# Attention's static order shifted by a few places, and Q and K loaded in three transfers a side

**Profile.** The page is one execution under the profiler, slowest core; times in us unless marked ns, Lnnn a source line. Parts: engine busy times, 40 slices in busy tenths (PEclk is TensorE's granted clock), DMA queues, the critical chain, the costliest instruction groups (busy, mean ns, idle before and its releaser), DMA issues.

```text
span 1871.8 us, 35636 instructions
## 1 busy us (share of the span) xinstructions
PE 1603.9 (86%) x13082; PEld 909.7 (49%) x13082; DVE 1223.2 (65%) x3014; ACT 1406.9 (75%) x1460; POOL 758.9 (41%) x362
## 2 busy tenths in 40 slices
PE   7999958888998898889889988987898879889993
PEld 4656533334443444344444434443444444379992
DVE  6867666735866685778578676857785767642234
ACT  2655457989898898989988997989899879961220
POOL 2252533443534444453445344444434464630003
PEclk9999978979997998899799978988997999899997
DMA  4699960156033605420560335054205601177783
GB/s 162 195 248 236 282 197 25 66 93 102 13 58 71 121 6 94 75 63 2 93 125 13 57 53 111 13 94 76 62 2 94 133 30 67 69 256 284 293 301 98
DMA packets 64066, 207.45 MB, mean 111 GB/s; under 512 B 15688, under 2 KB 25160, under 8 KB 50624
## 3 DMA queue, kind: packets, MB, share of 16 engines
q1 hardware_dynamic: 56608, 179.18, 39.3%
q0 software_dynamic: 7296, 26.09, 4.5%
HBM read 143.98 MB, written 61.24 MB: 110 GB/s over the span
## 4 chain that ended last, share of the span: by engine, by line
PE 38%; issue 14%; ACT 14%; DVE 8%; POOL 6%; DMA 1%; ACTq 0%; DVEq 0%; POOLq 0%
PE a_o L1228 7%; PE a_s L1213 6%; PE a_s L735 4%; PE a_s L747 4%; PE a_w L1273 4%; ACT a_PT L1410 4%; POOL a_R L1498 3%; ACT a_R L1419 3%; PE a_w L1285 3%; PE a_w L1241 3%; ACT a_Z L1428 2%; ACT a_R L1437 2%; PE a_w L1317 2%; PE a_w L1256 2%; DVE a_Z L1615 2%
## 5 line engine op out<-in xcount | busy, mean ns | idle before, releaser
L1410 ACT ACTIVATE a_PT<-a_s 128x1024 f32<-128x1024 f32 (+3 forms) x576 | 455.5, 806 | 141.1 <-PE a_s L1216 88.7
L1501 POOL TENSOR_TENSOR a_Z<-a_Z,a_R 128x2182 f32<-128x2182 f32 x64 | 290.6, 4541 | 350.1 <-ACT a_R L1422 335.0
L1213 PE MATMUL a_s<-Q,K 96*128 96x512 bf16 (+7 forms) x1152 | 341.7, 361 | 57.1 <-ACT a_PT L1410 33.7
L1498 POOL TENSOR_TENSOR a_R<-a_Z 128x2182 f32<-128x2182 f32 x64 | 256.6, 4010 | 321.5 <-DVE a_Z L1615 313.6
L1623 DVE TENSOR_REDUCE a_mx<-a_w 128x1 f32<-128x512 f32 (+2 forms) x576 | 307.2, 551 | 30.0 <-PE a_w L1244 17.8
L1615 DVE TENSOR_SCALAR_CACHE_REDUCE a_Z<-a_w 128x512 f32<-128x512 f32 (+7 forms) x384 | 203.0, 532 | 151.3 <-PE a_w L1259 68.2
L1228 PE MATMUL a_o<-a_PT,a_V 128*32 128x512 f32 (+3 forms) x1536 | 185.3, 559 | 38.1 <-ACT a_PT L1410 37.5
L1241 PE MATMUL a_w<-K,Q 96*128 96x512 bf16 (+2 forms) x576 | 189.4, 333 | 16.1 <-DVE a_PTh L1669 4.9
L1213 PEld LDWEIGHTS a_s<-Q,K 99*128 99x128 bf16 (+1 forms) x1152 | 110.5, 103 | 181.0 <-issue 89.5
L1669 DVE COPY a_PTh<-a_w 128x512 f32<-128x512 f32 (+1 forms) x256 | 156.7, 618 | 51.2 <-PE a_w L1273 49.0
L1273 PE MATMUL a_w<-ident,a_R 128*128 128x128 f32 (+1 forms) x1152 | 182.2, 285 | 5.7 <-DVEq L1645 2.6
(11 more groups left out here) (170 smaller groups left out, 2582.0 us busy)
## 6 DMA issues: line engine op xcount, KB each, us to landing
qk_parts<-pm SPq DMA_DIRECT2D x128, 192.0 KB, 3.4
Q<-qk_parts SPq DMA_DIRECT2D x192, 128.0 KB, 5.9
K<-qk_parts SPq DMA_DIRECT2D x192, 128.0 KB, 8.0
Q<-in_w SPq DMA_DIRECT2D x23, 1024.0 KB, 5.0
K<-in_w SPq DMA_DIRECT2D x23, 1024.0 KB, 7.1
v_rows<-p_vt SPq DMA_DIRECT2D x8, 2048.0 KB, 9.7
a_V<-v_rows SPq DMA_DIRECT2D x24, 512.0 KB, 11.4
xm<-in_xt SPq DMA_DIRECT2D x8, 1024.0 KB, 10.2
```

The costliest lines, as they stand in the source:

```text
L1213: m = pe.matmul(sB[x % 2][:, i, 0:w], Kb[0:r, slot_of(b, h), P * j:P * j + P], Qb[0:r, slot_of(b, h), t0:t0 + w], start=True, stop=not diag)
L1410: act.activation(PT[:, u % 2, 2 * k:2 * k + 2, 0:w], sB[x % 2][:, :, 0:w], ACT.Exp, scale=scale_of(GROUPS[g][2 * k])).then_inc(prob.sem, 1)
L1498: pool.tensor_tensor(r, z, z, ALU.mult).then_inc(z_sq.sem, 1)
L1501: pool.tensor_tensor(z, z, r, ALU.add).then_inc(z_sum.sem, 1)
```

**Starting point.**

| | before |
|---|---|
| median of 3 runs | 1867.06 us (1867.05 to 1871.69) |
| profiled execution, its own time | 1873.37 us |
| its span | 1871.8 us |
| PE busy | 1603.9 us, 86% |
| ACT busy | 1406.9 us, 75% |
| DVE busy | 1223.2 us, 65% |
| POOL busy | 758.9 us, 41% |

**Task.**

```python
# x: (8, 1024, 256); H = 16 heads of HD = 16: 6 dot-product, 4 hyperbolic, 6 cosine
q, k, v = split(x @ qkv_w.T); q, k = rotary(q), rotary(k)
def _sdpa(q, k, v, scale):                       # heads 0-5, and 10-15 on normalized q and k
    return softmax(q @ k.T * scale + causal) @ v
def _hyp_attn(q, k, v, curv):                    # heads 6-9
    inner = q @ k.T - tq * tk.T                  # tq = sqrt(1/curv + |q|^2), tk the same
    arg = maximum(-curv * inner, 1 + 1e-7)
    dis = sqrt(1 / curv) * arccosh(arg)
    return softmax(1 / (1e-6 + dis) + causal) @ v
x = layernorm(x + attention(x) @ proj_w.T + proj_b)
x = layernorm(x + experts(x))                    # 8 experts, top 2; reaches the first 1,024 tokens only
```

**Patch.** Two things. The order of parts in the 96 rows changes from six pairs written out to three groups: q's part 0 with k's parts 0, 1, 2; q's part 1 with k's 0, 1; q's part 2 with k's 0. Each group is one transfer a side, where q's part is read n times by a broadcast. Inside a group a row is dimension times n plus part. Second, in the list of places: READY moves for units 3 and 5, SPREAD (over how many places the arguments are spread) for units 0 and 7, two of the four hyperbolic exponentials of every unit, and a few single items.

```diff
-QPART = (0, 0, 1, 0, 2, 1)
-KPART = (0, 1, 0, 2, 0, 1)
-NPAIR = len(QPART)
+PAIRS = ((3, 0), (2, 1), (1, 2))
+NPAIR = sum(n for n, _ in PAIRS)
...
-    for qk, buf, order in ((0, Qb, QPART), (1, Kb, KPART)):
-        for r, part in enumerate(order):
-            src = qk_parts[b:b + 1, qk, part, 2 * BR * block:2 * BR * (block + 1), :]
-            found.append((g, buf, r * HD, (r + 1) * HD, (s0, s0 + 4, src.rearrange("o (d h) t -> d (o h) t", d=HD))))
...
+    for qk, buf in enumerate((Qb, Kb)):
+        r, t = 0, KR
+        for n, part in PAIRS:
+            src = qk_parts[b:b + 1, qk, :, 2 * BR * block:2 * BR * (block + 1), :]
+            src = src.rearrange("o s (d h) t -> d (o s) h t", d=HD)
+
+            src = src[:, part:part + 1].to_broadcast([HD, n, *src.shape[2:]]) if qk == 0 else src[:, 0:n]
+            found.append((g, buf, r, r + n * HD, (s0, s0 + 4, src)))
+            r += n * HD
...
-        READY = (17, 35, 49, 67, 87, 99, 118, 134)
-        SPREAD = (6, 3, 2, 2, 3, 1, 2, 1)
+        READY = (17, 35, 49, 68, 87, 98, 118, 134)
+        SPREAD = (5, 3, 2, 2, 3, 1, 2, 2)
...
-            for k, at in enumerate((22, 24, 27, 28)):
+            for k, at in enumerate((22, 25, 26, 28)):
                 put(ready + at, ("hyp_exp", n, k))
...
-        SUMS = {0: 119, 1: 123, 2: 147, 5: 149, 6: 149, 7: 163, 3: 178, 4: 179}
-        ROWS, PROJECT, STATISTICS = (40, 48, 55, 62, 73, 83, 90, 98), (42, 53, 56, 66, 81, 87, 95, 100), (49, 54, 65, 74, 84, 90, 96, 103)
+        SUMS = {0: 119, 1: 125, 2: 149, 5: 149, 6: 149, 7: 163, 3: 178, 4: 179}
+        ROWS, PROJECT, STATISTICS = (40, 48, 55, 62, 72, 83, 90, 98), (42, 53, 56, 66, 81, 86, 95, 100), (49, 55, 65, 74, 84, 93, 96, 103)
```

More of the change, by code:

```diff
@@ L626, in head_loads @@
         found.append((g, Kb, KR, KR + 3, (slot_of(b, N_DOT - 2), slot_of(b, N_DOT - 1) + 1, ones)))
-    for qk, buf, order in ((0, Qb, QPART), (1, Kb, KPART)):
-        for r, part in enumerate(order):
-            src = qk_parts[b:b + 1, qk, part, 2 * BR * block:2 * BR * (block + 1), :]
-            found.append((g, buf, r * HD, (r + 1) * HD, (s0, s0 + 4, src.rearrange("o (d h) t -> d (o h) t", d=HD))))
[L631 to L634, removed]
+    for qk, buf in enumerate((Qb, Kb)):
[6 more added lines that the diff above has]
+            r += n * HD
+            if g == 3:
+                for i in range(n):
+                    found.append((g, buf, t, t + 1, (s0, s0 + 4, t_parts[b:b + 1, part if qk == 0 else i,
+                                                                         qk * N_HYP:(qk + 1) * N_HYP, :])))
+                    t += 1
     return found
@@ L984, in attend @@
             put(STATISTICS[k], ("statistics", 0, n, n + 1))
-        for at, item in ((24, ("shift",)), (104, ("variance", 0)), (106, ("inverse_root", 0)), (112, ("newton", 0)), (113, ("normalize", 0, 0)), (115, ("normalize", 0, 1)), (116, ("mid_out",)), (117, ("add_bias",)), (119, ("statistics", 1, 0, NT // 2)), (120, ("statistics", 1, NT // 2, NT)), (126, ("variance", 1)), (127, ("inverse_root", 1)), (130, ("newton", 1)), (132, ("normalize", 1, 0)), (133, ("normalize", 1, 1)), (135, ("rows_out",)), (142, ("rows_in",))):
+        for at, item in ((24, ("shift",)), (104, ("variance", 0)), (106, ("inverse_root", 0)), (112, ("newton", 0)), (113, ("normalize", 0, 0)), (114, ("normalize", 0, 1)), (116, ("mid_out",)), (117, ("add_bias",)), (119, ("statistics", 1, 0, NT // 2)), (120, ("statistics", 1, NT // 2, NT)), (126, ("variance", 1)), (127, ("inverse_root", 1)), (130, ("newton", 1)), (132, ("normalize", 1, 0)), (133, ("normalize", 1, 1)), (135, ("rows_out",)), (142, ("rows_in",))):
             put(at, item)
```

**Predicted.** It took a batch's end to be set by ScalarE's 154.55 us of work plus some 17.5 us of holes. Transfers 0 us and the order 3 us less gave 1864 us, range 1849 to 1876.

**Outcome.** Run time went up by 0.8%.

The changed kernel took 1884.4 us (median of 4 runs, 1880.11 to 1886.35), the kernel before 1867.05 us: 1.008 times as long, with a 95% interval of 1.0063 to 1.0097. (Ratios are given with their intervals as they were estimated from all runs; the quotient of two medians, here 1.009, can differ by about 0.001.) The forecast was 1864 us, and 1884.4 us lies above its range. The profiled execution of the changed kernel is its fastest run (1880.11 us, span 1878.5 us), and that of the kernel before took 1873.37 us, more than any of its timed runs; so the two traces show 6.7 us of the 17 us.

What follows compares the result with a forecast made beforehand.

Steps and rivals of the forecast that it cites:

- what a moved place is worth: Attention loop: a place is worth 1.2 us; about one hole less per batch, half given back, 8 x 0.4 = 3 us less.
- The rival that it named: Attention: a later turn holds its PSUM bank and TensorE's queue, about 1 us a batch, 1875 us; slower had chance 0.23.
- The transfers: 0 us forecast: Attention loads of Q and K: fewer issues free some 2.5 us a group on SyncE's queue, where nobody waits: 0 us.
- Projection doesn't change: Projection stage, named together with the expert stage: neither changes.
- The range: Whole kernel: from 1849 to 1876 us around the predicted 1864 us.

**Why the prediction was wrong.**

**The main cause.** The kernel became slower because two moves of the list meet: the chain of hyperbolic unit 5 one place earlier (its READY 98 instead of 99), and the turn of sums of tile 1 (the transposes in front of its division) two places later (125 instead of 123). With the first alone put back the changed kernel fell from 1884.4 us to 1857.56 us, with the second alone to 1867.73 us. The first puts two functions of 2.02 us each in front of a dot-product exponential that TensorE waits for. TensorE stands 3.86 us, and two steps later ScalarE stands 2.88 us for scores (0.81 us before). The second stands where ScalarE would catch up: in front of one later exponential it has a hole of 1.31 us before, 0.00 us with the turn put back, and still 1.50 us in the changed kernel. A batch takes 174.2 us instead of 171.8.

**What bounds the kernel.** The forecast said that no engine of a batch is at its limit, and that its end is ScalarE's fixed work plus its holes before the exponentials. That held: over six batches ScalarE was busy for 919.7 us, beside 920.7 us before, and the holes before the dot-product exponentials grew from 102.7 to 117.5 us, as much as the 14.5 us by which these batches got longer.

**The step that failed: what a moved place is worth.** The forecast took a place to be 1.2 us of time, priced a moved item by the mean hole, 0.75 and 0.9 us, and came to 3 us less in all; 14.5 us more were measured in six batches. A place is not 1.2 us of time. It is an order between neighbours: moving unit 5's logarithm and root from place 102 to 101 put 4.04 us of ScalarE's work in front of the exponential at 102, and the hole on TensorE in front of the matmuls with V that use it went from none to 3.86 us. The list shows which moves do this without a run, since exponentials and scores stand at even places and the products with V in the second place of each step: the moves to weigh are those that cross one of them.

**The move that it didn't weigh by itself.** It spoke of turns, rows and statistics together, as moved by one to three places. The turn of sums moved from behind the scores of one step to in front of the scores of the next. With unit 5 at its old place this cost nothing (1857.56 us, against 1863.18 us with the transfers alone changed); with unit 5 early it cost 17 us.

**The rival that it named.** A later turn that holds TensorE's queue, about 1 us a batch, 1875 us. The turn of sums is half of the cause, and the direction was right; the size was too small, since it left out that the turn meets an earlier delay. The loss is 2.4 us a batch in the trace. That the turn held up the scores by its place in TensorE's queue is seen (1.12 us in front of them); that a held PSUM bank played a part is not shown.

**The transfers: 0 us forecast, 7 us won.** With the new transfers alone the kernel took 1863.18 us beside 1870.1 us. The forecast looked for waits in attention, found none, and there it was right: a batch took 172.0 us with the transfers alone changed and 171.8 us before, and the larger transfers landed in about the same time. Its step from there, that nobody waits for SyncE's queue, and its "Projection doesn't change" were the second failure. The loads of Q and K for the first batch are issued in the projection stage, each of four groups ahead of a load of x, and TensorE waited for x in the kernel before, 8.2 us in all. With the new transfers a group and its few small loads were issued in 5.0 to 5.9 us instead of 7.0 to 7.3, so x was issued sooner, 7.5 us over the four; and the DMA engines were busy for 89% of the time from 100 to 240 us instead of 96%. Which of the two gave the 7 us was not separated.

**The range.** It assumed that moves by one place give or take about 1 us a batch. The new places with the old transfers cost 24.5 us.

**What stays open.** The moves of unit 3, the spreads, the two hyperbolic exponentials and the other single items were not tried one by one; together with the turn of sums they do no harm once unit 5 is back (0.9952 times, beside 0.996 for the transfers alone, with intervals that overlap). TensorE's clock doesn't explain the loss against the kernel before, as both were granted 0.91 over six batches; but with unit 5 back it was 0.94, and TensorE did the same work in 877.3 us instead of 892.6 us. How much of the 27 us between these two the clock carries was not separated.

**What to carry to other kernels.**

In a fixed order of in-order engines, read a move by what it crosses. Before the item and behind it, list which engine waits for the neighbour, and price the move by the item's own duration, not by a mean hole. Two moves that are each nearly harmless can add up to more than their sum, because one makes a delay and the other takes the slack that would absorb it: test them in pairs. Tell a lasting delay from a mere swap by reading on: unit 5's inverse, 2.1 us put in front of an exponential, made that exponential late and not the next one. And look for the effect of a transfer in every stage in which it is issued, and for what is issued behind it on the same queue.

**What the runs showed of the hardware.**

Halving the number of transfers of Q and K at the same bytes made the DMA engines less busy. The page's line of the hardware queue, before and then after:

```profile
q1 hardware_dynamic: 56608, 179.18, 39.3%
```
```profile
q1 hardware_dynamic: 53536, 179.17, 34.9%
```

The difference is 3072 packets, all of them under 512 B (15688 and 12616 on the pages), which is 16 for each of the 192 transfers that went. In attention the DMA share went from 0.35 to 0.29 at the same 64 GB/s. The Trainium skill, DMA: Bandwidth & Descriptors, section "Why a DMA increments its semaphore by 16 and not by 1", states that each DMA engine that takes part in a transfer ends with a write of its own to the semaphore. By that rule, with 16 engines, a transfer has 16 such small packets, and the trace agrees: 3072 packets of 4 B for 192 transfers.

The small packets are not where the time went. By the traces' records of packets, all those of 4 B took 242 us before and 132 us after, added over the engines. The packets of 8 KB, some 12,320 in either kernel, took a mean of 0.615 us before and 0.521 us after, which is 1160 us less of the 1236 us by which all packets together fell. With the new transfers this mean was 0.521 to 0.531 us in all seven kernels, and with the old ones 0.608 and 0.615 us. Why the large packets got faster is open: the new transfers are fewer, and they also read and write in another order.

TensorE's clock fell with a hole of 3 to 5 us. With unit 5 early TensorE stood 3.0 to 4.8 us in front of the matmuls with V of step 25, in each of six batches of five kernels, and each time the granted clock was at its lower level (1.2 GHz of 2.4) in the hole or just behind it. With unit 5 on time this hole was 0.4 us or less in all four kernels, and the clock did not fall in it (in two batches of one kernel it fell some 4 us later). In the changed kernel the lower level then lasted for 6.8 us (a granted clock of 0.53 in the window from 1081.9 to 1088.7 us), with TensorE busy for 5.50 of them, and a matmul of 256 columns of scores took 0.40 us instead of 0.28 us.

Over six batches the same list of work took TensorE 892.56 us in the changed kernel at a granted clock of 0.91, and with unit 5 back it took:

```profile
437.80:1461.50 1023.70, 877.34 (x8317) 453.71 (x8316) 722.03 (x2034) 919.74 (x889) 462.48 (x170) 0.94 0.30 65
```

The clock does not go by the sum of such waits. From 700 to 1400 us TensorE waited 33.1 us for the dot-product exponentials in the kernel before, at a granted clock of 0.92, and 59.3 us with the single items put back, at 0.93.
